# One norm chain, three attention groups and weighings summed on TensorE in a path, attention and expert kernel

## The edit

The attention groups become three pairs of a long and a short query tile, and each is begun half a tile later. The two partial sums of `weigh` are no longer added on VectorE: `path_of` has one more product. The variances of both norms, of sequence b - 1 and of sequence b - 2, go through one chain of 12 columns in `var_of` and `scale_of`, in which the inverse root starts from the bits of the variance and takes three Newton steps; before, GpSimd raised to the power -0.5 and one step followed in each of two chains. ScalarE normalises all rows and writes the second norm's rows straight into `xrow`. `save_h` adds the path's rows to x1 ahead of the attention, with hb in two buffers. GpSimd's products are split into parts, which wait for other semaphores and stand at other places among the tiles. The router's probabilities, choice and ranks of a sequence move to the next body, and a body B + 2 is added. The added lines and what stands around them; removed lines of the longer parts are in the kernel above:

```diff
-GROUPS = [[0, 1, 2], [3], [4], [5]]
-PLACE = {0: 0, 2: P, 1: 4 * P, 3: 0, 4: 0, 5: 0}
+GROUPS = [[5, 0], [4, 1], [3, 2]]
+NG = len(GROUPS)
+PLACE = {5: 0, 0: 6 * P, 4: 0, 1: 5 * P, 3: 0, 2: 4 * P}
+WIDE = 7 * P
+RSQRT = 1597463007.0
...
+            def products2(n, part):
+
+                if part == 0:
+                    pool.wait_ge(v_in, 16 * 7 * (n + 1))
+                    after(pool, a2_ready, n)
+                    after(pool, c2_ready, n)
+                    g.tensor_tensor(p1[:, 0:U], b1i[:], vj[:], ALU.mult)
+                    g.tensor_tensor(q1[:, 1:U + 1], g1i[:], vj[:], ALU.mult)
+                else:
+                    g.tensor_tensor(half2[:], a1i[:], vj[:], ALU.mult).then_inc(p1_ready, 1)
+
+            def products3(n, q):
+
+                if q == 0:
+                    pool.wait_ge(c2_ready, n + 1)
+                    pool.wait_ge(vk_in, 16 * 2 * (n + 1))
+                    after(pool, a3_ready, 4 * n)
+                g.tensor_tensor(p3[:, q, 0:U], c2[:], vk[:, q, :], ALU.mult)
+                ins = g.tensor_tensor(q3[:, q, 1:U + 1], e2[:], vk[:, q, :], ALU.mult)
+                if q % 2:
+                    ins.then_inc(p3_ready, 1)
             def save_h(a):
                 pool.wait_ge(h_ready, T * a + T)
+                pool.wait_ge(x1_ready, a + 1)
+                g.tensor_tensor(hb[:, a % 2], hb[:, a % 2], x1, ALU.add).then_inc(h_saved, 1)
...
             def body(b, tok, att, fin, out_):
+                for i in range(T):
+                    n, s = 2 * b + 1 + i // 3, i % 3
+                    this, ahead = tok and n < UNITS, tok and n + 1 < UNITS
+                    if i < 2 and 4 <= b < B + 3:
+                        scatter(b - 4, 2 * i + 2)
+                        scatter(b - 4, 2 * i + 3)
+                    if i == 5 and 3 <= b:
+                        rows_ready(b - 3)
+                        for m in range(2 if b < B + 2 else T):
+                            scatter(b - 3, m)
+                    if this and s == 0:
+                        pool.wait_ge(pk_lo, n + 1)
+                        products3(n, 2)
+                        products3(n, 3)
+                    if ahead and s == 1:
+                        pool.wait_ge(a3_lo, 2 * n + 1)
+                        products2(n + 1, 0)
+                        products2(n + 1, 1)
+                    if i == 1 and att:
+                        save_h(b - 1)
+                    if ahead and s == 2:
+                        products3(n + 1, 0)
+                        products3(n + 1, 1)
...
+            def norm_of(r, src, dst, at, tiles, done):
+
+                act.wait_ge(ln_scale, r + 1)
+                for i in tiles:
+                    ins = a_.activation(dst[:, i, :], src[:, i, :], ACT.Identity, bias=nw[:, 5, at + i:at + i + 1],
+                                        scale=nw[:, 3, at + i:at + i + 1])
                 ins.then_inc(done, 1)
...
-                a_.activation(kk[:, 4:6, :], psW[:, T * P:(T + 2) * P], ACT.Copy).then_inc(k_ready, 1)
+                a_.activation(kk[:, 4:6, :], psW[:, T * P:(T + 2) * P], ACT.Copy)
+                a_.activation(kk[:, 0:4, :], psO[:].rearrange("p (k e) -> p k e", e=D), ACT.Copy).then_inc(k_ready, 1)
...
+                    n, hh, s = 2 * b + 1 + i // 3, 1 - i // 3, i % 3
+                    prep = tok and n < UNITS
+                    if i == 0 and fin:
+                        pT_copy(f, 2)
+                    if i == 3 and att:
+                        k_copy(a)
+                    if i == 3 and fin:
+                        x2T_copy(f, 0)
+                    if prep and s == 0:
                         pk_upper(n, hh)
+                    if i >= 4 and att:
+                        pT_copy(a, i - 4)
+                    if prep and s > 0:
+                        a3_upper(n, hh, s - 1)
+                    if i == 1 and att:
+                        norm_of(b - 1, hb[:, a % 2], x1, 0, range(T), x1_ready)
+                    if i == 0 and att:
                         h_of(a, T - 1)
+                    if i > 0 and tok:
+                        h_of(b, i - 1)
+                    if i == 2 and att:
+                        x1T_copy(a)
+                    if i == 2 and fin:
+                        after(act, scattered, 16 * 2 * T * (f - 1))
+                        norm_of(b - 1, h1, xrow[:, f % 2, :, 0:D], T, range(T), x2_ready)
+                    if i >= 3 and att:
+                        exp_of(a, i - 3)
+                    if i == 3 and fin:
+                        x2T_copy(f, 1)
+                    if i == 4 and fin:
+                        router_exp(f)
...
+                    vl, part = v_all[:, (T * b + i) * C + n:(T * b + i) * C + n + 1], dyp[:, i % 2, m % 2, :]
                     if n == 0:
+                        after(dve, path_sum, T * b + i - 1)
                     if n < 2:
                         ins = d.tensor_scalar(part, blk, vl, None, ALU.mult)
                     else:
                         dve.wait_ge(weighed, n0 + n - 1)
                         ins = d.scalar_tensor_tensor(part, blk, vl, part, ALU.mult, ALU.add)
                     ins.then_inc(weighed, 1)
+
+            def var_of(b, att, fin):
+
+                a, f, r = b - 1, b - 2, b - 1
+                after(dve, x1_ready, min(r, B))
+                after(dve, x2_ready, f)
+                if att:
+                    dve.wait_ge(h_ready, T * a + T)
+                    for i in (T - 2, T - 1):
+                        ins = d.bn_stats(stats[:, i, :], hb[:, a % 2, i, :])
+                    dve.wait_ge(st1_done, (T - 2) * (a + 1))
+                if fin:
+                    dve.wait_ge(attended, NG * (f + 1))
+                    for q in GROUPS[-1]:
+                        ins = d.bn_stats(stats[:, T + q, :], h1[:, q, :])
+                    dve.wait_ge(st2_done, (NG - 1) * (f + 1))
+                link = Link(dve, ch_ln, r * N_LN, 6)
                 link(ins)
                 me, m2e, mo, m2o = (stats[:, :, c] for c in (1, 2, 4, 5))
                 mean, dif, var = (nw[:, c, :] for c in range(3))
...
                 link(d.tensor_tensor(dif, dif, dif, ALU.mult))
                 d.tensor_scalar(mean, mean, 0.5, None, ALU.mult)
                 link(d.tensor_scalar(var, var, 1.0 / D, EPS, ALU.mult, ALU.add))
+                link(d.scalar_tensor_tensor(var, dif, 0.25, var, ALU.mult, ALU.add))
+                link(d.tensor_scalar(nw[:, 3, :].bitcast(I32), var.bitcast(I32), -0.5, RSQRT, ALU.mult, ALU.add))
                 link.end()
+
+            def scale_of(r):
                 mean, var, y, t = (nw[:, c, :] for c in (0, 2, 3, 4))
+                link = Link(dve, ch_ln, r * N_LN + 6, N_LN - 6)
+                for _ in range(3):
+                    link(d.scalar_tensor_tensor(t, y, -0.5, y, ALU.mult, ALU.mult))
+                    link(d.tensor_tensor(t, t, var, ALU.mult))
+                    link(d.scalar_tensor_tensor(y, t, 1.5, y, ALU.add, ALU.mult))
                 link.end()
+                d.scalar_tensor_tensor(nw[:, 5, :], mean, -1.0, y, ALU.mult, ALU.mult).then_inc(ln_scale, 1)
...
+                dve.wait_ge(exp_ready, NG * a + gi + 1)
+                qs, c = GROUPS[gi], 2 * gi
+                link = Link(dve, ch_att, NG * a + gi, 1)
+                link(d.reciprocal(rinv[:, c:c + 2], rowsum[:, c:c + 2]))
+                link.end()
+                dve.wait_ge(pv_psum, NG * a + gi + 1)
                 dve.wait_ge(h_saved, a + 1)
                 after(dve, h_stored, 32 * a)
                 after(dve, x2_ready, a)
+                for s, q in enumerate(qs):
+                    ins = d.scalar_tensor_tensor(h1[:, q, :], psO[:, s * D:(s + 1) * D], rinv[:, c + s:c + s + 1],
+                                                 hb[:, a % 2, q, :], ALU.mult, ALU.add)
+                ins.then_inc(attended, 1)
...
+            def body(b, tok, att, fin, link=None):
                 a, f = b - 1, b - 2
                 for i in range(T):
+                    n, hh, s = 2 * b + 1 + i // 3, 1 - i // 3, i % 3
+                    this, ahead = tok and n < UNITS, tok and n + 1 < UNITS
                     if i >= 2 and tok:
                         stats1(b, i - 2)
                     if tok:
                         weigh(b, i, 0)
+                    if i == 4 and fin:
+                        link = router_logits(f)
+                    if att and i >= 3:
+                        negmax_of(a, i - 3)
+                    if this and s == 2:
+                        a3_lower(n, hh, 1)
+                    if i == 1 and (att or fin):
+                        scale_of(b - 1)
+                    if this and s < 2:
+                        level3(n, hh, s)
+                    if i == 0 and fin:
+                        attend(f, 2)
+                    if i == 0 and (att or fin):
+                        var_of(b, att, fin)
+                    if this and s == 0:
+                        pk_lower(n, hh)
```

(165 more changed lines are left out.)

207 lines of the change are left out of this document (39 added, 168 removed).

## What the kernel has to compute

```python
def reference(x, tok_W, tok_b, attn_W, router_w, router_b, w1, b1, w2, b2):
    h = tok(x, tok_W, tok_b)                 # x: 16 x 750 x 7
    h = h + attn(layernorm(h), attn_W)
    h = h + ffn(layernorm(h), router_w, router_b, w1, b1, w2, b2)

def tok(inp, W, b):                          # signature of depth 4 over the channels, time first
    # each step v = x[t+1] - x[t]; e_1 = v, e_k+1 = e_k (x) v / (k + 1)
    # level_k += e_k + sum over i of level_i (x) e_k-i-1 ; 8 + 64 + 512 + 4096 values
    return sigs @ W.T + b                    # 16 x 749 x 128

def attn(x, W):                              # causal; x itself is the query
    K = x @ W.T
    return x + softmax(x @ K.T + mask) @ K

def ffn(x, ...):                             # 16 experts, width 512, top 2 of the softmax
    gates = top2(softmax(x @ router_w.T + router_b))
    return sum_e gates[:, e] * (gelu(x @ w1[e].T + b1[e]) @ w2[e].T + b2[e])
```

## The kernel as it stood

| what | value |
|---|---|
| time, median of 3 | 1773.51 us (1770.92 to 1773.87) |
| the profiled execution: its own time, its span | 1773.05 us, 1771.2 us |
| TensorE busy over the span (PE) | 1442.6 us, 81% |
| VectorE (DVE) | 1294.8 us, 73% |
| ScalarE (ACT) | 580.6 us, 33% |
| GpSimd (POOL) | 988.7 us, 56% |
| mean granted clock of TensorE | 0.929 of full speed |

### Profiler output for the unedited kernel

One profiled execution on the slowest core, in us unless ns is written; L12 is line 12 of the kernel. 1 busy time (PEld: TensorE's weight loads), 2 busy tenths in 40 slices (PEclk: granted clock), 3 DMA queues, 4 the chain that ended last, 5 costly groups with the idle time before them and its releaser, 6 DMA issues. The chain is left out here.

```text
span 1771.2 us, 31019 instructions
## 1 busy us (share of the span) xinstructions
PE 1442.6 (81%) x8599; PEld 1240.9 (70%) x8600; DVE 1294.8 (73%) x3783; ACT 580.6 (33%) x1431; POOL 988.7 (56%) x868
## 2 busy tenths in 40 slices
PE   0689879898798987989879898796289899889981
PEld 0578767676676766767667677675189888888881
DVE  4697888888889889888897888964466566655660
ACT  2112312222132222322222222222067565555660
POOL 2654444638356373463744647413557777777774
PEclk9999989999899999999999999997589999999996
DMA  6521211212112221121311212013334444444442
GB/s 205 173 58 56 64 49 53 70 49 77 50 56 63 57 81 48 54 73 47 82 50 51 75 45 82 18 58 101 95 61 71 61 66 62 65 62 65 67 62 28
DMA packets 115411, 120.00 MB, mean 68 GB/s; under 512 B 15757, under 2 KB 106090, under 8 KB 115178
## 3 DMA queue, kind: packets, MB, share of 16 engines
q1 hardware_dynamic: 74554, 84.50, 16.9%
q0 software_dynamic: 37664, 27.29, 10.8%
q10 hardware_dynamic: 3088, 6.98, 1.3%
HBM read 80.14 MB, written 38.58 MB: 67 GB/s over the span
## 5 line engine op out<-in xcount | busy, mean ns | idle before, releaser
L547 POOL DMA_INDIRECT out<-yr,destu x218 | 345.3, 1584 | 138.4 <-issue 67.4
L478 POOL TENSOR_TENSOR p<-c,vk 128x384 f32<-128x384 f32 x128 | 129.8, 1014 | 460.6 <-DVE pk L804 460.6
L1202 PE MATMUL psM<-w4h,a3l 128*128 128x512 f32 x768 | 336.3, 438 | 47.0 <-DVE a3l L822 47.0
L1202 PE MATMUL psM<-w4l,a3h 128*128 128x512 f32 x768 | 317.1, 413 | 0.0
L1202 PE MATMUL psM<-w4h,a3h 128*128 128x512 f32 x768 | 316.2, 412 | 0.0
L498 POOL DMA_INDIRECT sorted_x<-xrow,posu x192 | 202.4, 1054 | 59.2 <-issue 55.8
L839 DVE SCALAR_TENSOR_TENSOR dyp<-psM,v_all,dyp 128x128 f32<-128x128 f32 x576 | 164.7, 340 | 80.6 <-PE psM L1207 80.6
L1202 PEld LDWEIGHTS psM<-w4h,a3l 128*128 128x128 f32 x768 | 154.7, 201 | 77.1 <-issue 47.4
L620 ACT ACTIVATE wide_f<-psW,negmax 128x128 f32<-128x128 f32 (+2 forms) x96 | 60.3, 632 | 371.3 <-DVE negmax L905 371.3
L1202 PEld LDWEIGHTS psM<-w4h,a3h 128*128 128x128 f32 x768 | 153.4, 200 | 38.3
L1202 PEld LDWEIGHTS psM<-w4l,a3h 128*128 128x128 f32 x768 | 154.8, 202 | 29.6
(11 more groups left out here) (231 smaller groups left out, 3190.8 us busy)
## 6 DMA issues: line engine op xcount, KB each, us to landing
vk<-path_rows SPq DMA_DIRECT2D x64, 384.0 KB, 5.0
xg<-sorted_x SPq DMA_DIRECT2D x112, 132.0 KB, 2.1
w_all<-w SPq DMA_DIRECT2D x2, 4096.0 KB, 15.2
vj<-path_rows SPq DMA_DIRECT2D x32, 192.0 KB
b1i<-path_rows SPq DMA_DIRECT2D x64, 96.0 KB
g1i<-path_rows SPq DMA_DIRECT2D x64, 96.0 KB
a1i<-path_rows SPq DMA_DIRECT2D x64, 96.0 KB
out<-h SPq DMA_DIRECT2D x16, 320.0 KB
```

Source lines behind the costliest of these rows:

```text
L478: g.tensor_tensor(p3[:, q, 0:U], c2[:], vk[:, q, :], ALU.mult)
L547: g.indirect_dma_start(out=out, out_offset=bass.IndirectOffsetOnAxis(ap=destu[:, k, s:s + 1], axis=0), in_=yr[:, k, s * D:(s + 1) * D], in ...
L1202: t_.matmul(o, left, right[:, q, cols], start=first, stop=False)
```

## Expected

TensorE and VectorE together were taken to bound the path-and-attention stage. 28 us gained less costs on TensorE gave net 19 of 200 us, 107 us of about 1,130: 1773.5 - 107 = 1666 us, range 1618 to 1715.

## Measured

New time over old: 0.9153, so faster.

The changed kernel takes 1620.9 us (median of 4, 1619.65 to 1622.26) against 1772.2 us for the kernel before beside it (median of 4, 1765.54 to 1773.87). The ratio is 0.9153, with a 95% interval of 0.9126 to 0.9179: 151 us, 8.5%, faster.

What follows compares the result with a forecast made beforehand.

Steps and rivals of the forecast that it cites:

- the drain: After the last path product, with one more body to run: put at no cost.
- The bound: Path-and-attention stage: TensorE (172.1 of 200 us busy) and VectorE (171.3) bound it together; nearly all TensorE's 27.9 idle us is VectorE late.
- The waits that go: TensorE's waits per 200 us: 14 of 16.1 us for normalised rows and 8 of 10.0 us for summed products come back.
- The later place: First transposes on TensorE come half a tile later; counted within the 14 and 8 us of waits given back.
- The clock: TensorE's granted clock of 0.95 loses 8.6 us per 200; with fewer stops 6 us come back.
- The second product: A second path product per tile on TensorE: at most 7.3 us per 200, about 5 as one of a pipelined pair.
- The stalls of 4 us: Scores, row maximum, exponential and transposes have one half tile between them: 4 us of TensorE stalls per 200.
- the way in which the kernel was to end slower: Half tile too short for the exponential: three groups each stop TensorE about 4 us, clock falls, VectorE's scans late; about 1,825 us.
- the change takes work from VectorE: Adds into dy, one norm's normalising, residual adds, a copy and a tiny-operation chain leave VectorE: 30 to 35 of 171 us.

## Review

### Why the prediction was right, and where its sizes were off

The main cause: in the kernel before, TensorE waited for a VectorE that was itself held up behind GpSimd ahead of these waits, and the change takes the held-up operations out of TensorE's way. Of the 167.7 us gained between the first and the last path product, 120 us are idle time of TensorE that is gone (137.4 us before, 17.2 after); the rest is its clock, 0.95 before and 1.00 after, less one more product per tile. That collisions matter, and not only the amount of VectorE's work, is shown by a pair of runs: a ninth operation of 0.29 us per tile, added to the changed kernel, cost 91 us when both inputs lay in SBUF and 6 us when one lay in PSUM. And with GpSimd's two pacing waits left out, and not one operation more or less, the kernel took 1731.4 instead of 1620.9 us. Both were done to the changed kernel; that collisions also made the long stops of the kernel before is read from its trace: the 16.5 us of VectorE ahead of such a stop of 5.3 us hold 7.5 us in which operations are longer than their fastest equals, against 1.0 us at that place after. No run takes the collisions alone out of the kernel before.

The prediction was 1666 us with a range of 1618 to 1715 us, and 1620.9 us lies in it, 3 us from its fast end. The point was 45 us too slow, and that the time is in the range at all is in part luck: the 13.1 us that the drain lost, which the prediction put at nothing, offset a part of the gain that it missed. Point by point, with what was measured over the 95 tiles scaled to 17 tiles, which is 200 us of the kernel before:

- The bound. It said that TensorE and VectorE bound the stage together, with TensorE's 27.9 idle us per 200 due to VectorE. Right: in the same stretch 3.7 us are left, in which TensorE waits for the weighings of a tile.
- The waits that go. It gave back 14 of the 16.1 us for the normalised rows and 8 of the 10.0 us for the summed products, 22 us. Measured, 21.5 us of idle time went: 13.6 for the rows, 5.3 for the summed products and 2.6 for the exponentials, which were not in its sum. The later place has its share: with the transposes half a tile earlier the kernel took 1664.5 us and stood 2.7 us per body for them in the steady stretch.
- The clock. It gave back 6 of 8.6 us. This is its largest miss: apart from the second product, TensorE's busy time fell by 84.5 us, 15.1 us per 17 tiles. The main products alone make 9.4 of it; the rest lies in smaller groups and is not taken apart. In the changed kernel the granted clock of this stage is 1.00, the higher of the two levels (2.4 GHz) throughout, where the 0.95 of before mixes in stretches at 1.2 GHz. What the lower level does is seen in the run without pacing waits: after the stop of 3.50 us, products of 0.39 us took 0.63 us.
- The second product, put at 5 us per 200, took 6.6 us.
- The stalls of 4 us for scores, maximum, exponential and transposes within half a tile did not come. TensorE has no such wait between the first and the last path product, so the way in which the kernel was to end slower did not come about either.
- The drain, put at no cost, cost 13.1 us.
- In sum it expected 19 us less per 200. The stage gave 1.77 us per tile, 30 us per 17 tiles: 21.5 + 15.1 - 6.6.

The reason behind these terms was mis-sized too: "the change takes work from VectorE", 30 to 35 us per 200, priced by busy time. As an amount it was high: VectorE's busy time fell from 9.91 to 8.50 us per tile, 24 us per 17 tiles, and it contains the time in which an operation stands still. An estimate of that part, from each group's time above its fastest operation (only operations over 0.15 us longer counted): about 140 us over the 95 tiles before and 105 us after. So some 100 of the 134 us by which VectorE is less busy are work that is gone, and collisions are by no means gone: they stand elsewhere. In the two norm chains they made about 90 us before and 18 us after. Here is one line of the chains before, then the chain's longest line after, and then the line that is held up most after (a difference of 128x768, 0.93 us undisturbed):

```profile
L856 DVE TENSOR_TENSOR nw<-st 128x6 f32<-128x6 f32 x29 | 16.7, 577 | 0.0
...
L861 DVE SCALAR_TENSOR_TENSOR nw<-nw 128x12 f32<-128x12 f32 x45 | 19.6, 436 | 1.0
...
L807 DVE TENSOR_TENSOR a3l<-a,a3h 128x768 fp32r<-128x768 f32 x62 | 98.4, 1587 | 0.0
```

How much the 100 us of work that is gone bring by themselves is open. An operation that was not held up cost little in the changed kernel: 28 us of it (96 x 0.29 us, an input in PSUM) cost 6 us.

As a measure of the gain the amount was wrong. By amount, the add of the partial sums is 0.29 us of work per tile, yet put back alone into the changed kernel it took 1.45 us in the mean and cost 68 us. The prediction read past the sign of this in the timeline of before: three of the linked operations on 6 numbers per partition took 0.93 to 0.97 us instead of 0.17 us, and each ended with one of GpSimd's products:

```profile
691.30 1.02 POOL L478 TENSOR_TENSOR p<-c,vk 128x384 f32<-128x384 f32 x1
691.37 0.97 DVE L856 TENSOR_TENSOR nw<-st 128x6 f32<-128x6 f32 x1
692.28 1.01 POOL L479 TENSOR_TENSOR q<-e,vk 128x384 f32<-128x384 f32 x1
692.38 0.93 DVE L857 TENSOR_TENSOR nw<-nw 128x6 f32<-128x6 f32 x1
693.24 1.02 POOL L478 TENSOR_TENSOR p<-c,vk 128x384 f32<-128x384 f32 x1
693.34 0.95 DVE L858 TENSOR_SCALAR nw<-nw 128x6 f32<-128x6 f32 x1
```

These rows lie in a stretch of 16.5 us that ends with a stop of TensorE. VectorE is busy for 15.9 us of it, and 7.5 of these are lengthening (an estimate: the time above each group's fastest operation): five operations of the first norm's chain, the add into dy, one operation of the second chain, two of the last four ahead of the rows, and one of the rows. TensorE stood for 5.3 us behind it. The view of windows, and the first transposes:

```profile
690.18:706.68 16.50, 9.49 (x49) 7.35 (x47) 15.91 (x38) 1.72 (x3) 15.47 (x16) 0.99 0.26 71
...
706.68 1.54 PE L1224 MATMUL psW<-ident,wide_f 128*128 128x128 f32 x6 [5.34 <-DVE wide_f L875]
```

Ahead of 14 of the 16 such transposes before, the same stretch holds 7.2 to 7.7 us of lengthening. In the changed kernel the 16.5 us up to the end of the chain hold 1.0 us, in each of four bodies looked at, and TensorE's stop is gone.

The inverse root that GpSimd raised to a power before, behind its products in the queue, is not what the rows waited for: in the whole run VectorE waited for it once, 1.5 us.

In the changed kernel the second half of this chain starts as GpSimd finishes a group of products and then runs beside its scatters. Only the first operation is long, the others take 0.17 us:

```profile
663.27 1.18 DVE L861 SCALAR_TENSOR_TENSOR nw<-nw 128x12 f32<-128x12 f32 x1
663.39 1.02 POOL L480 TENSOR_TENSOR q<-e,vk 128x384 f32<-128x384 f32 x1
...
664.48 0.17 DVE L862 TENSOR_TENSOR nw<-nw 128x12 f32<-128x12 f32 x1
664.58 1.00 POOL L493 DMA_INDIRECT sorted_x<-xrow,posu  x1 [0.17 <-issue]
664.69 0.17 DVE L863 SCALAR_TENSOR_TENSOR nw<-nw 128x12 f32<-128x12 f32 x1
664.89 0.17 DVE L861 SCALAR_TENSOR_TENSOR nw<-nw 128x12 f32<-128x12 f32 x1
```

A difference of 128x768 (L807) took 4.25 us at 671.26 us, and TensorE did not wait for it.

The parts do not add up, and are not meant to: undone alone, the later transposes give back 44 us, the add 68 us, the pacing 110 us, and all of VectorE's work together 163 us, more than the whole gain. Each of them lets a stop back in that the others had cleared away. What each part would bring alone to the kernel before was not tried.

### What to carry to other kernels

When GpSimd and VectorE both work from SBUF, price a VectorE operation by where it can meet a GpSimd burst and by who stands in line behind it, not by its own length: ahead of a TensorE wait, one of 0.29 us can cost 4.6 us. Give the sum to TensorE (in PSUM), keep an input in PSUM, or pace GpSimd by a semaphore so that its bursts fall beside operations with an input in PSUM, or where no engine waits for VectorE. To find it in a profile, look for tiny operations whose mean is several times the length of their equals.

### What the runs showed of the hardware

VectorE operations with two inputs in SBUF, and TENSOR_SCALAR operations with one, stood still for GpSimd's tensor operations, one of 128x12 for 4.61 us. Operations with an input in PSUM did not: the ninth kept to 0.29 us in all 96 cases (290 to 294 ns), the weighings to 354 ns at most in all eight kernels. Nor did every operation on SBUF: a BATCH_NORM_STATS2, with one input, never took more than 297 ns. The Trainium skill, "SBUF — State Buffer", section "SBUF: two separate sides", has a lock on a port pair that GpSimd shares with VectorE operations in a 2-port mode or with two SBUF inputs, held for the whole instruction. The ninth operation per tile agrees with it: 91 us with both inputs in SBUF, 6 us with one in PSUM.

One thing differs from that page. It speaks of one instruction, about 1.0 us here, and in the kernel before the short operations did get in after each product (0.93 to 0.97 us). In the other runs one stood for a whole burst of four (4.60, 4.61, 4.86 us). What decides between the two is open; no run here isolates it.
